# Expert weights by DMA from SyncE instead of a ScalarE copy, in a routed expert and attention kernel

## The chip, the cores and the metric

One core of a Trainium2 chip. The time is the device time of one execution in microseconds (us), and the kernel before takes 956.29 us, the median of three runs (955.94 to 957.88).

## What is computed

Three layers with residual sums, on 4 x 1024 tokens of 128 features in float32: half an expert layer, attention with 16 heads of 8 features, and again half an expert layer with the same weights.

```python
x = x + 0.5 * ffn(layernorm(x), Wr, br, W1, b1, W2, b2)
x = x + attn(layernorm(x), Wq, Wk, Wv, Wo, qn_w, kn_w)
x = x + 0.5 * ffn(layernorm(x), Wr, br, W1, b1, W2, b2)

def ffn(x, ...):                     # E = 8 experts, each token goes to its best 2
    scores = x @ Wr + br
    weights = softmax(scores of the best 2, the others -inf)
    for i in range(E):
        h = relu(x_chosen @ W1[i] + b1[i])      # 128 -> 512
        out += (h @ W2[i] + b2[i]) * weights[..., i]   # 512 -> 128
```

## The kernel before

The program is written by hand, engine by engine, with semaphores; there is no scheduler. Three stages follow each other: experts(0), attend, experts(1). In the prediction they are stage one, two and three.

**The expert stages.** A router picks two experts a token. GpSimd scatters each token's normalised row (scatter, L753) to a table in DRAM that is sorted by expert. The table is worked off in NST = 39 tiles of 256 rows, each belonging to one expert. Which rows and which expert tile n has is known at run time only: VectorE writes the row offset r_at and the weight offset w_at (assign, L961), in three groups of token tiles, so that the first tiles can begin before all tokens are routed. Stage one's groups start at tiles 0, 5 and 13, stage three's at 0, 9 and 17. N = 39 f + n counts tiles over both stages (f is 0 or 1).

**One tile.** SyncE gathers its rows (load, L654, into one of XSLOTS = 4 slots of xs). TensorE turns them (turn, L1333), VectorE copies them to xst and counts xst_full (L1005). TensorE multiplies by W1 in four chunks (L1360), ScalarE adds the bias and takes the relu (L1287), TensorE multiplies by W2 into one bank (L1373), ScalarE adds b2 into yt and counts yt_full (L1292). In the next tile's time TensorE turns yt back (back, L1342), VectorE copies it out (rows, L1007), and GpSimd sends it to its place in DRAM (send, L756). On TensorE the order in tile n is: turn(n+1), L1360 of n, back(n-1), the small products of other work, L1373 of n. In stage one the last 12 tiles carry the first batch's attention preparation beside them (PREFIX, which starts at tile 27).

**The weights of a tile.** All eight experts' weights lie in SBUF (weights[f]). Since the offset is known only at run time, fetch on ScalarE (L1271) loads w_at[n] to a register and copies 1029 columns to one of two slots of wbuf, after yt_full says that tile n-2 is finished with the slot. It counts w_full, for which TensorE waits before L1360. ScalarE issues fetch(n+1) between the last relu of tile n and its yt.

**SyncE.** Its queue is one list in program order; a wait in it holds all that is behind. In experts(f) it holds load(0..2) and then for every n: if n + 4 is the last group's first tile, the eight stores of zeros that close the experts' regions (blank_ends, L681, with a wait for the plan); load(n+3); and at the tiles of LOAD_AT (27 in stage one, 28 and 32 in stage three) a fetch of finished results for VectorE's combine (fetch, L668, which waits until enough results are out). The other fetches follow after the loop. load waits for the group's plan and scatter at a group's first tile, and otherwise for xst_full of tile n-4.

**VectorE.** It runs through the same tiles in order: turned(n+1), rows(n-1), then the routing, combines and preparation listed for this tile (BESIDE, PREFIX). combine (L982, its work is L988) waits for the fetch of its tokens. In stage one the first combines stand at tile 27, in stage three at tile 29.

**Between the stages.** ScalarE and SyncE wait for bias_in, with which VectorE says that the biases stand among the weights (place_biases, L1027, L1029). In stage two weights[f] and the memory of wbuf (arena) hold keys, queries and probabilities.

## Time and profile before

| | before |
|---|---|
| median of three runs | 956.29 us (955.94 to 957.88) |
| the profiled execution | 956.26 us, its span 954.4 us |
| mean granted TensorE clock in it | 0.974 of full speed |
| TensorE products, busy | 796.8 us (83%) |
| ScalarE, busy | 734.7 us (77%) |
| VectorE, busy | 472.5 us (50%) |
| GpSimd, busy | 338.4 us (35%) |
| memory traffic of the transfers | 52.77 MB, 55 GB/s over the span |

The page gives times from the start of the span. Busy time says what an engine did, not what the end waited for; for that there are the chain of work that ended last, followed back from the last instruction, and the lists of who waited for whom. SPq, POOLq and the like are an engine's own queue: the moments at which it issues.

### The profile page before, as it was taken

Reading aid. Unit: us, or ns where it says so; the run is one execution under the profiler, and the core shown is the slowest. Engines: PE = TensorE matmul, PEld = TensorE weight load, DVE = VectorE, ACT = ScalarE, POOL = GpSimd, SP = SyncE. Lnnn points to the kernel's source line nnn. Section 1 sums busy time; section 2 is a strip of 40 time slices with the busy share of each in tenths; the row PEclk is TensorE's granted clock in tenths of the full one; section 3 lists DMA queues with packets and bytes.
Section 4 is the critical chain, followed back from the end, with each engine's and each line's share of the span. In section 5 each row is a group of like instructions: output and inputs, shape, how many; then the busy total and the mean of one; then the engine's idle time right before and its main releaser. Section 6 shows DMA issues by size and latency. Waiting matters only on the chain.

```text
span 954.4 us, 16520 instructions
## 1 busy us (share of the span) xinstructions
PE 796.8 (83%) x5445; PEld 420.3 (44%) x5445; DVE 472.5 (50%) x1781; ACT 734.7 (77%) x987; POOL 338.4 (35%) x405
## 2 busy tenths in 40 slices
PE   3319969998777989898889888999889979999992
PEld 3308858876631222222222222232212258888881
DVE  5775712266756556532565455343523457522353
ACT  0016748875559998999899999999999946888881
POOL 2573677735530111010210001100371334776542
PEclk9999989999989999999999999999999979999996
DMA  8421332232011000000000000006011012432424
GB/s 247 102 81 49 93 96 87 81 103 82 9 48 45 2 1 1 1 2 1 1 2 1 2 1 1 2 1 177 23 54 38 21 37 58 117 104 79 153 79 132
DMA packets 65017, 52.77 MB, mean 55 GB/s; under 512 B 7766, under 2 KB 58759, under 8 KB 64928
## 3 DMA queue, kind: packets, MB, share of 16 engines
q1 hardware_dynamic: 55840, 34.72, 13.3%
q0 software_dynamic: 9088, 16.94, 5.4%
q8 instruction: 46, 0.75, 0.3%
q14 instruction: 43, 0.35, 0.1%
HBM read 29.56 MB, written 23.90 MB: 56 GB/s over the span
## 4 chain that ended last, share of the span: by engine, by line
PE 46%; ACT 21%; DVE 15%; issue 12%; POOL 4%; DMA 1%; ACTq 0%; POOLq 0%; DVEq 0%; SPq 0%
ACT arena L1314 21%; PE psum L1360 12%; PE psum L1373 11%; PE psum L1459 9%; PE psum L1445 3%; PE psum L1392 3%; POOL sorted_x L753 2%; PE psum L1421 2%; PE psum L1339 1%; PE psum L1348 1%; PE psum L1403 1%; DVE XN L852 1%; DVE oT L1035 1%; DVE X L988 1%; DVE stats L841 1%
## 5 line engine op out<-in xcount | busy, mean ns | idle before, releaser
L1314 ACT ACTIVATE arena<-psum 128x1024 f32<-128x1024 f32 x512 | 474.6, 1130 | 26.7 <-PE psum L1445 26.4
L1459 PE MATMUL psum<-arena,V 128*16 128x512 f32 x2048 | 271.9, 603 | 14.4 <-DVE oT L1035 13.8
L753 POOL DMA_INDIRECT sorted_x<-XN,dest x128 | 124.0, 969 | 168.1 <-DVE dest L916 130.6
L1287 ACT ACTIVATE arena<-psum,arena 128x256 f32<-128x256 f32 x312 | 138.3, 473 | 40.0 <-PE psum L1360 39.7
L1360 PE MATMUL psum<-arena 128*128 128x256 f32 x624 | 153.3, 390 | 1.7 <-ACT arena L1279 1.0
L1373 PE MATMUL psum<-arena 128*128 128x256 f32 x624 | 150.2, 384 | 0.0
L1445 PE MATMUL psum<-weights 32*128 32x512 f16 x1024 | 101.9, 388 | 44.0 <-ACT arena L1314 38.9
L761 POOL DMA_INDIRECT chosen_y<-own,y_at x108 | 105.7, 978 | 79.4 <-DVE own L1012 55.3
L1360 PEld LDWEIGHTS psum<-arena 128*128 128x128 f32 x624 | 115.8, 196 | 16.2 <-DVE arena L1005 2.4
L1373 PEld LDWEIGHTS psum<-arena 128*128 128x128 f32 x624 | 114.8, 194 | 13.7
L770 POOL TENSOR_TENSOR sq<-qk 128x256 f32<-128x256 f32 x32 | 19.8, 618 | 221.0 <-DVE V L1087 221.0
L1445 PEld LDWEIGHTS psum<-weights 32*128 32x128 f16 x1024 | 26.0, 91 | 161.5 <-ACT arena L1314 128.8
L1279 ACT ACTIVATE arena<-weights 128x1029 f32 x78 | 82.9, 1063 | 13.8 <-issue 13.8
L1292 ACT ACTIVATE arena<-psum,arena 128x256 f32<-128x256 f32 x78 | 36.9, 473 | 45.5 <-PE psum L1373 45.2
L1459 PEld LDWEIGHTS psum<-arena,V 128*16 128x16 f32 x2048 | 33.6, 94 | 75.8 <-issue 44.5
L780 POOL TENSOR_TENSOR qh<-qk,rs 128x256 f32<-128x256 f32 x32 | 20.2, 631 | 110.4 <-DVE stack L1076 83.1
L1339 PE MATMUL psum<-ident,xs 128*128 128x128 f32 x156 | 31.3, 284 | 29.4 <-DVE w_o L1249 18.8
L761 POOL DMA_INDIRECT chosen_y<-arena,y_at x48 | 46.9, 977 | 19.6 <-issue 11.5
L1267 ACT ACT_TABLE_LOAD x1 | 1.3, 1283 | 67.7 <-DVE weights L1029 67.7
L1002 DVE SCALAR_TENSOR_TENSOR y_at<-xs,code 128x2 int32<-128x2 f32 x78 | 17.5, 224 | 69.9 <-PE psum L1339 69.7
L1012 DVE COPY own<-psum 128x256 f32<-128x256 f32 x54 | 22.8, 423 | 54.9 <-PE psum L1348 54.9
L988 DVE SCALAR_TENSOR_TENSOR X<-weights,gate,X 128x128 f32<-128x128 f32 x128 | 42.8, 355 | 10.4 <-DMA weights<-chosen_y 8.1
(167 smaller groups left out, 766.5 us busy)
## 6 DMA issues: line engine op xcount, KB each, us to landing
xs<-sorted_x SPq DMA_DIRECT2D x78, 130.0 KB, 2.2
weights<-chosen_y SPq DMA_DIRECT2D x5, 1024.0 KB, 5.3
weights<-in_L_ffn_W_dram SPq DMA_DIRECT2D x2, 2048.0 KB, 8.9
weights<-in_L_ffn_W_dram SPq DMA_DIRECT2D x16, 256.0 KB, 6.4
sorted_x<-zeros SPq DMA_DIRECT2D x23, 130.0 KB, 2.6
sorted_x<-XN,dest POOLq DMA_INDIRECT x128, 2.3
weights<-chosen_y SPq DMA_DIRECT2D x1, 2048.0 KB, 8.4
chosen_y<-own,y_at POOLq DMA_INDIRECT x108, 2.3
```

Of the source, the lines that this page charges most:

```text
L753: pool.indirect_dma_start(xs_dram, bass.IndirectOffsetOnAxis(ap=dest[:, k, i:i + 1], axis=0), XN[:, i, :], None).then_inc(scattered[G.g], 16)
L761: pool.indirect_dma_start(y_dram, bass.IndirectOffsetOnAxis(ap=y_at[:, n, j:j + 1], axis=0), ys[N % YSLOTS][:, j, :], None, bounds_check=2 ...
L988: ins = dve.scalar_tensor_tensor(out=X[:, t, :], in0=chosen[f][:, at, k, :], scalar=gate[k][:, t:t + 1], in1=X[:, t, :], op0=ALU.mult, op1 ...
L1279: act.activation(wbuf[:, N % 2, 0:WUSED], weights[f][:, bass.ds(at, WUSED)], ACT.Copy)\
L1287: act.activation(hid[:, N % 2, c, :], bank[c][:, 0:ST], ACT.Relu, bias=wbuf[:, N % 2, B1_AT + c:B1_AT + c + 1]).then_inc(relu_done, 1)
L1292: act.activation(yt[:, N % 2, :], bank[6][:, 0:ST], ACT.Identity, bias=wbuf[:, N % 2, B2_AT:B2_AT + 1]).then_inc(yt_full, 1)
L1314: act.activation(probs[:, u % PSLOTS, :], psum[:, at:at + 2, :].rearrange("p b n -> p (b n)"), ACT.Exp, scale=UNSCALE).then_inc(exp_done, 1)
L1339: mm = pe.transpose(bank[4][:, j * P:(j + 1) * P], xs[:, N % XSLOTS, j, 0:D], ident[:, :])
L1360: pe.matmul(bank[c][:, 0:ST], wbuf[:, N % 2, c * P:(c + 1) * P], xst[:, N % 2, :], start=True, stop=True).then_inc(h_full, 1)
L1373: mm = pe.matmul(bank[6][:, 0:ST], wbuf[:, N % 2, W2_AT + c * D:W2_AT + (c + 1) * D], hid[:, N % 2, c, :], start=(c == 0), stop=(c == HC - 1))
L1445: mm = pe.matmul(bank[to], kT[b % 2][rows, g, c * P:(c + 1) * P], qT[b % 2][rows, g, half * 512:(half + 1) * 512], start=True, stop=True)
L1459: mm = pe.matmul(bank[6][32 * j:32 * j + VW, :], V[:, b % 2, c, 4 * g + j, :], probs[:, u % PSLOTS, j % 2 * 512:(j % 2 + 1) * 512], start= ...
```

## The change

The copy on ScalarE goes, and with it w_full. SyncE gets load_w(n), which does the same wait for the plan, loads w_at[n] to a register and starts a DMA from weights[f] to one of WSLOTS = 3 slots of wbuf; each slot has a semaphore of its own, for which TensorE and ScalarE wait. load_w(n) waits for yt_full of tile N-3. It stands in SyncE's list as load_w(0), load_w(1) behind load(0..2), and then load_w(n+2) behind load(n+3) in iteration n, ahead of a fetch. In load_w(0) SyncE waits for bias_in. VectorE's wait at the head of attend is for yt_full instead of w_full. wbuf grows by 1032 columns, and what follows it in arena moves up.

```diff
+WSLOTS = 3
...
-        wbuf = carve([P, 2, WSTEP])
+        wbuf = carve([P, WSLOTS, WSTEP])
...
-        w_full = sem("w_full")
+        w_in = [sem(f"w_in{k}") for k in range(WSLOTS)]
...
+                def load_w(n):
+
+                    N = f * NST + n
+                    if n == 0:
+                        sp.wait_ge(bias_in, f + 1)
+                        if f == 0:
+                            sp.wait_ge(w_loaded, 16 * LOADS_W)
+                    for G in PHASES[f * GROUPS:(f + 1) * GROUPS]:
+                        if n == G.first:
+                            sp.wait_ge(planned, G.ph + 1)
+                    if N >= WSLOTS:
+                        sp.wait_ge(yt_full, N - WSLOTS + 1)
+                    at = sp.value_load(w_at[0:1, n:n + 1], min_val=0, max_val=(E - 1) * WSTEP)
+                    sp.dma_start(wbuf[:, N % WSLOTS, 0:WUSED], weights[f][:, bass.ds(at, WUSED)])\
+                        .then_inc(w_in[N % WSLOTS], 16)
...
                 for n in range(XSLOTS - 1):
                     load(n)
+                for n in range(WSLOTS - 1):
+                    load_w(n)
                 for n in range(NST):
                     if n + XSLOTS == PHASES[f * GROUPS + GROUPS - 1].first:
                         blank_ends()
                     if n + XSLOTS - 1 < NST:
                         load(n + XSLOTS - 1)
+                    if n + WSLOTS - 1 < NST:
+                        load_w(n + WSLOTS - 1)
                     if n in LOAD_AT[f]:
                         fetch(LOAD_AT[f].index(n))
...
-                dve.wait_ge(w_full, NST)
+                dve.wait_ge(yt_full, NST)
...
-                def fetch(n):
-                    N = f * NST + n
-                    for G in PHASES[f * GROUPS:(f + 1) * GROUPS]:
-                        if n == G.first:
-                            act.wait_ge(planned, G.ph + 1)
-                    at = act.value_load(w_at[0:1, n:n + 1], min_val=0, max_val=(E - 1) * WSTEP)
-                    if N >= 2:
-                        act.wait_ge(yt_full, N - 1)
-                    act.activation(wbuf[:, N % 2, 0:WUSED], weights[f][:, bass.ds(at, WUSED)], ACT.Copy)\
-                        .then_inc(w_full, 1)
-
-                fetch(0)
                 for n in range(NST):
                     N = f * NST + n
+                    act.wait_ge(w_in[N % WSLOTS], 16 * (N // WSLOTS + 1))
                     for c in range(HC):
...
-                    if n + 1 < NST:
-                        fetch(n + 1)
...
-                    pe.wait_ge(w_full, N + 1)
+                    pe.wait_ge(w_in[N % WSLOTS], 16 * (N // WSLOTS + 1))
```

## Rows read from the trace of the kernel before

**Rows 1.** The page, chain that ended last: its shares of the span by line.
```profile
ACT arena L1314 21%; PE psum L1360 12%; PE psum L1373 11%; PE psum L1459 9%; PE psum L1445 3%; PE psum L1392 3%; POOL sorted_x L753 2%; PE psum L1421 2%; PE psum L1339 1%; PE psum L1348 1%; PE psum L1403 1%; DVE XN L852 1%; DVE oT L1035 1%;
```

**Rows 2.** The page, groups of instructions: busy us, mean ns, idle before and releaser.
```profile
L1279 ACT ACTIVATE arena<-weights 128x1029 f32 x78 | 82.9, 1063 | 13.8 <-issue 13.8
```

**Rows 3.** Timeline (start us, us, engine, line, operation), one steady tile of stage one.
```profile
172.76 0.47 ACT L1292 ACTIVATE arena<-psum,arena 128x256 f32<-128x256 f32 x1 [0.25 <-PE psum L1373]
172.77 1.89 PE L1360 MATMUL psum<-arena 128*128 128x256 f32 x8
...
174.72 1.89 PE L1373 MATMUL psum<-arena 128*128 128x256 f32 x8
...
175.34 1.06 ACT L1279 ACTIVATE arena<-weights 128x1029 f32 x1 [0.16 <-issue]
```

**Rows 4.** Whom TensorE waited for, 69 to 325: us, times, longest.
```profile
PE psum L1339 <- DMA xs<-sorted_x: 7.6, 2, 6.5
...
PE psum L1360 <- ACT arena L1279: 1.0, 1, 1.0
```

**Rows 5.** DMA issues (count, KB, us to landing); last row: chain that ended last.
```profile
xs<-sorted_x SPq DMA_DIRECT2D x78, 130.0 KB, 2.2
weights<-chosen_y SPq DMA_DIRECT2D x5, 1024.0 KB, 5.3
...
weights<-chosen_y SPq DMA_DIRECT2D x1, 2048.0 KB, 8.4
...
942.14 3.62 DMA weights<-chosen_y
```

**Rows 6.** Timeline, first tile of stage one.
```profile
67.50 0.17 DVE L1029 COPY weights<-bias_cols 128x8 f32<-128x8 f32 x1
...
70.44 3.75 PE L1360 MATMUL psum<-arena 128*128 128x256 f32 x8 [1.03 <-ACT arena L1279]
```

**Rows 7.** Timeline, first tile of stage three.
```profile
774.57 0.17 DVE L1029 COPY weights<-bias_cols 128x8 f32<-128x8 f32 x1
...
776.62 3.75 PE L1360 MATMUL psum<-arena 128*128 128x256 f32 x8 [0.63 <-DVE arena L1005]
```

**Rows 8.** Timeline and chain, tiles 8, 11 and 12 of stage one.
```profile
111.58 1.89 PE L1360 MATMUL psum<-arena 128*128 128x256 f32 x8
111.72 8.54 SPq L686 DMA_DIRECT2D sorted_x<-zeros  x8
...
124.49 1.89 PE L1360 MATMUL psum<-arena 128*128 128x256 f32 x8
...
129.09 2.34 DMA sorted_x<-XN,dest
...
132.21 2.62 DMA xs<-sorted_x
...
135.35 3.62 PE L1360 MATMUL psum<-arena 128*128 128x256 f32 x8
```

**Rows 9.** Timeline, tiles 12 and 15 of stage three, with SyncE's queue.
```profile
826.31 9.08 SPq L686 DMA_DIRECT2D sorted_x<-zeros  x8
...
830.81 1.89 PE L1360 MATMUL psum<-arena 128*128 128x256 f32 x8
...
836.29 4.08 SPq L666 DMA_DIRECT2D xs<-sorted_x  x2
...
842.50 1.96 PE L1360 MATMUL psum<-arena 128*128 128x256 f32 x8
```

**Rows 10.** Timeline, tile 27 of stage one, with SyncE's queue.
```profile
189.85 0.38 SPq L666 DMA_DIRECT2D xs<-sorted_x  x1
190.65 0.37 SPq L678 DMA_DIRECT2D weights<-chosen_y  x1
...
196.14 1.89 PE L1360 MATMUL psum<-arena 128*128 128x256 f32 x8
...
198.63 2.68 DVE L988 SCALAR_TENSOR_TENSOR X<-weights,gate,X 128x128 f32<-128x128 f32 x8
```

**Rows 11.** Timeline, VectorE's first combines of stage three (tile 29).
```profile
899.82 2.03 DVE L988 SCALAR_TENSOR_TENSOR X<-weights,gate,X 128x128 f32<-128x128 f32 x6
```

More of the change, by code:

```diff
@@ L1287, in experts @@
                         act.activation(hid[:, N % 2, c, :], bank[c][:, 0:ST], ACT.Relu,
-                                       bias=wbuf[:, N % 2, B1_AT + c:B1_AT + c + 1]).then_inc(relu_done, 1)
-                    if n + 1 < NST:
-                        fetch(n + 1)
+                                       bias=wbuf[:, N % WSLOTS, B1_AT + c:B1_AT + c + 1]).then_inc(relu_done, 1)
                     act.wait_ge(y_full, N + 1)
                     act.activation(yt[:, N % 2, :], bank[6][:, 0:ST], ACT.Identity,
-                                   bias=wbuf[:, N % 2, B2_AT:B2_AT + 1]).then_inc(yt_full, 1)
+                                   bias=wbuf[:, N % WSLOTS, B2_AT:B2_AT + 1]).then_inc(yt_full, 1)
                     if (f, n) in GATES:
@@ L1357, in experts @@
                     pe.wait_ge(xst_full, N + 1)
-                    pe.wait_ge(w_full, N + 1)
+                    pe.wait_ge(w_in[N % WSLOTS], 16 * (N // WSLOTS + 1))
                     for c in range(HC):
-                        pe.matmul(bank[c][:, 0:ST], wbuf[:, N % 2, c * P:(c + 1) * P], xst[:, N % 2, :],
+                        pe.matmul(bank[c][:, 0:ST], wbuf[:, N % WSLOTS, c * P:(c + 1) * P], xst[:, N % 2, :],
                                   start=True, stop=True).then_inc(h_full, 1)
@@ L1372, in experts @@
                         pe.wait_ge(relu_done, N * HC + c + 1)
-                        mm = pe.matmul(bank[6][:, 0:ST], wbuf[:, N % 2, W2_AT + c * D:W2_AT + (c + 1) * D],
+                        mm = pe.matmul(bank[6][:, 0:ST], wbuf[:, N % WSLOTS, W2_AT + c * D:W2_AT + (c + 1) * D],
                                        hid[:, N % 2, c, :], start=(c == 0), stop=(c == HC - 1))
```

## Prediction, before the changed kernel was run

> **What bounds the kernel now.** I read the chain of work that ended last first [rows 1]: of its 954.4 us, ScalarE's exponential of attention at L1314, which the change does not touch, carries 21%, and TensorE's two expert products (L1360, L1373) 12% and 11%. The copy at L1279 is not among its large parts, although it is 78 x 1.063 = 82.9 us of busy time [rows 2]. The steady tile shows why [rows 3]. TensorE's first product runs 172.77 to 174.66 and its second (L1373) 174.72 to 176.61; the copy lies beside the second (175.34 to 176.40) and ends before ScalarE's next input, the end of L1373, exists. The beat is 3.9 us (three tiles between 830.81 and 842.50 [rows 9]). I then asked whom TensorE waited for in the first expert stage (69 to 325 us) [rows 4]: for the copy once, 1.0 us, and for gathered rows 7.6 us. So of the 82.9 us about 1 us can come back directly. What is left to price is what the change asks of SyncE, whose queue sets when everything else lands.
>
> In what follows t_n is the start of tile n's L1360; stage one is the first expert layer, stage three the second one.
>
> **What is removed.** 78 copies and as many register loads on ScalarE: worth 1.0 us (the one wait), at the first tile of stage one, where a longer wait takes its place, below. Elsewhere 0, covered by TensorE's own products; were that cover gone, a tile could win no more than the 1.06 us of its copy.
>
> **What is added: one transfer.** 128 x 1029 x 4 bytes = 514.5 KB from SBUF to SBUF, an operation that no row of this trace shows. Nearest is a load of 512 KB that leaves SyncE at 942.14 and ends 3.62 us later [rows 5]. I take L = 3.6 us from issue to landing. The bounds are the 130 KB gather (2.2 us) below and the 1 MB load (5.3 us) above; less than 2.2 has no reason, as a quarter of the bytes takes that long. The Trainium skill, page "DMA: Bandwidth & Descriptors", section "Anatomy of one DMA", fits about 2.0 us plus bytes by 436 GB/s for a transfer that GpSimd issues; that estimate would be 3.2 us and the sum below would be 1.8 us smaller. The row decides, as it is of this kernel's own queue.
>
> **What is added: SyncE's part of a tile.** An issue with a register load in front costs SyncE 1.17 us where nothing holds it: eight stores of zeros stand within 8.54 us, (8.54 - 0.37) / 7 [rows 8]. From a semaphore to the issue behind it 0.78 us pass: the last scatter lands at 129.09 + 2.34 = 131.43 and the gather behind it leaves at 132.21 [rows 8]. Two issues a tile are 2.3 of 3.9 us, so SyncE does not become the bound by itself. In the steady state load_w(n+2) waits for yt of tile n-1, which ScalarE ends 0.46 us after t_n (172.76 + 0.47 against 172.77 [rows 3]), so it leaves at t_n + 1.2 and must have landed by t_n + 7.8: 6.6 us for a transfer of 3.6. This is free. VectorE's wait at the head of attention (yt_full for w_full) is free too: queued behind it is all of its attention work, but the row copy ahead of it has already waited for that tile.
>
> **What is moved: everything behind load_w on SyncE.** Before, SyncE ran up to four tiles ahead of TensorE, since a gather waits only for a slot of xs. Now every iteration holds a wait for yt, so SyncE enters iteration n+1 no earlier than t_n + 1.2. Steady gathers keep nearly three tiles of lead. Three kinds of place have no such lead, each in both stages.
>
> (a) First tile of stage one. bias_in comes at 67.50 + 0.17 = 67.67. load_w(0) leaves at 68.4, lands at 72.0; L1360 started at 70.44 [rows 6]. +1.6 us. VectorE's routing work and GpSimd's scatter hang on this tile's fills, so nothing later takes it back.
>
> (b) Last group of stage one. load_w(12) stands behind load(13), which waits for the scatter and leaves at 132.21; so w lands at 132.21 + 1.17 + 3.6 = 137.0, while L1360 of tile 12 started at 135.35 [rows 8]. +1.6 us. Tile 11 is late as well: the stores of zeros, which began at 111.72, now start behind yt of tile 7 at 111.58 + 1.2 + 1.17 = 113.9, load_w(11) leaves after them and a gather at about 124.4 and lands at 128.0 against 124.49. But TensorE then stood 6.5 us for the gather of tile 13 [rows 4], which hides these 3.5.
>
> (c) The first fetch of results in stage one stands behind load_w(29). It left at 190.65, 0.8 us after a gather; now it leaves at t_27 + 1.2 + 0.8 = t_27 + 2.0. Its 1 MB take 5.3 us and lie behind 514 KB just issued, for which I add 1.0: landed at t_27 + 8.3. VectorE's combine began at 198.63 = t_27 + 2.5 [rows 10]. A stall of 5.8 us. From this block on the chain runs through VectorE (layer norm, then the projections), so it stays, less some 0.4 for which it waited for TensorE anyway. +5.4 us.
>
> (d) First tile of stage three. bias_in at 774.57 + 0.17 = 774.74, issue at 775.5, landed at 779.1, against 776.62 [rows 7]. +2.5 us.
>
> (e) Last group of stage three. The stores of zeros began at 826.31, before t_12 = 830.81 [rows 9]; now load_w(14) leaves at t_12 + 1.2, the first store at + 2.4, the last, by the (9.08 - 0.37) / 7 = 1.24 us of this place, at + 11.1, load(16) at + 12.3, load_w(15) at + 13.5, landed at + 17.1. TensorE wants it at three beats, + 11.7. +5.4 us. After it load(17) waits for the zeros (it left at 836.29 + 4.08 - 0.37 = 840.0, 5.0 after the last store, so now about + 16.1), load_w(16) leaves at + 17.3 and lands at + 20.9, just ahead of its need at + 21.0.
>
> (f) First fetch of stage three, 2 MB, 8.4 us [rows 5], behind load_w(30): issued at t_28 + 2.0, landed, with the same 1.0, at t_28 + 11.4. The combine of the next tile's block wants it 2.5 us into that tile as in (c), at t_28 + 6.4, and began then without a wait (899.82, 2.03 us of work [rows 11]). VectorE is 5.0 us late; after the combines and 0.6 us of copies the rows of tile 31 come at about t_28 + 14.0, and L1360 of tile 31 starts at + 14.3 in place of + 11.7. Its blocks are shorter than a beat here, so it is paid once. +2.6 us.
>
> **Sum.** 1.6 + 1.6 + 5.4 + 2.5 + 5.4 + 2.6 = 19.1 us. The profiled execution took 956.26 us (span 954.4), the median of the three runs, 956.29, to 0.03. So 975.4 us. Each us of L moves (a), (b), (d), (e) by one and (c), (f) by about 0.3, together 4.6: L = 2.2 gives + 12.7, L = 5.3 gives + 26.9. The clock adds an unknown on both sides: after the 6.5 us of standing still in (b) the first product took 3.62 us instead of 1.89 [rows 3, 8]; with tile 11 late that pause is split, which may give back 1.7 us or a little more, while the new pause in (e), 5.4 us in two pieces, may cost as much. I set both to zero.
>
> The same section of the skill says that transfers wait on no semaphore and that the wait happens on the issuing sequencer before dispatch. By that rule a fetch behind a held load_w is held with it, which is my mechanism; the trace agrees, as eight stores pass in one group of 8.54 us with no gather between them.
>
> **Rivals.**
> A. The held queue costs less than I say: only the landings are paid, (a), (b), (d), and one of the larger three. 5.7 + 2.6 to 5.4, so 964.6 to 967.4. For it: VectorE has idle time in most tiles. Against it: the combines of rows 10 and 11 begin at once, with no reserve shown. Chance 0.18.
> B. The transfer is slow. With three buffers a beat is at least (1.2 + L) / 2, so from L = 6.6 us every tile pays. At L = 8.4, the 2 MB row, it is 4.8 us for 3.9, at some 60 of the 78 tiles: + 54, about 1,010 us. Reading and writing the same memory speaks for it, the 1 MB in 5.3 us against. Chance 0.07.
> C. The change does not do what it says: load_w comes only one tile ahead where SyncE is held elsewhere (a fetch whose results are not out). Each such tile costs up to a beat of 3.9 us, and three of them beside my sum give 987. Chance 0.04.
> D. All is covered: TensorE waits in (a) to (f) for other things. 955 to 958. Chance 0.06.
> E. Faster: the copy reads and writes 1029 columns beside L1373, and if that slows TensorE's reads, its end quickens every tile. To outweigh 19.1 us over 78 tiles it must give 0.245 us each; from 0.26 it would end below today's time. If it gave 0.3, the whole is 23.4 - 19.1 = 4.3 us faster, 952. Against it: L1360, with no copy beside it, takes the same 1.89 us as L1373 [rows 3]. Chance 0.05.
>
> **How the numbers follow.** The forecast, all six terms, has 0.60 and spans 969 to 983 (L = 2.2 to 5.3). The range of eight in ten takes in rival A and a little for the clock: 964 to 985, with 0.78. A measurement of this kernel can tell about 0.2% (1.9 us) from no change. Faster by over that 0.05 (E), within it 0.06 (D), slower 0.89 (forecast, A, B, C).
>
> **What would show it.** Groups by line: L1279 gone, ScalarE some 83 us less busy, and no gain by it. Issues: a new row of 78 transfers of 514 KB with the landing time L; a us off there is 4.6 us off in the sum. Whom TensorE waited for: new waits of L1360 on this transfer at tiles 0 and 12 of stage one and 0 and 15 of stage three, the last near 5 us. VectorE's L988 waits for a load near t_27 of stage one and t_29 of stage three. The steady beat stays 3.9. If L988 does not wait, (c) and (f) were wrong; if L1360 waits in every tile, B is right; if L1373 falls below 1.89 us, E.

## The result and the profile after

The changed kernel takes 979.38 us (median, 976.50 to 981.59) against 957.09 us (955.94 to 960.35) for the kernel before on the same chip: 1.0226 times, 95% interval 1.0188 to 1.0263, or 22.3 us slower. The profiled execution took 981.59 us (span 979.8, mean granted clock 0.964 against 0.974), so its span is 25.4 us longer than before's, 3 us more than the medians differ. The terms below are read from it.

Line numbers have moved: L1360 is now L1368 (first product), L1373 is L1381 (second), L988 is L1009 (VectorE's combine), L1005 is L1026 (VectorE's copy of gathered rows, which frees the first product), L1314 is L1322; L682 is the issue of weights, L667 of gathers, L695 of fetches of results, L703 of zeros.

From the page of the changed kernel: busy times, chain, groups, DMA issues.
```profile
PE 806.6 (82%) x5445; PEld 425.2 (43%) x5445; DVE 472.7 (48%) x1781; ACT 648.1 (66%) x909; POOL 339.1 (35%) x405
...
ACT arena L1322 21%; PE psum L1368 10%; PE psum L1381 9%; PE psum L1467 9%; PE psum L1453 3%; PE psum L1400 2%; POOL sorted_x L774 2%; DMA weights<-chosen_y 2%; PE psum L1429 2%; DVE X L1009 1%; PE psum L1411 1%; DMA arena<-weights 1%; DVE XN L873 1%; PE psum L1356 1%; PE psum L1347 1%
...
L1368 PE MATMUL psum<-arena 128*128 128x256 f32 x624 | 158.1, 399 | 9.4 <-DMA arena<-weights 9.3
L1381 PE MATMUL psum<-arena 128*128 128x256 f32 x624 | 152.1, 388 | 0.0
...
L1009 DVE SCALAR_TENSOR_TENSOR X<-weights,gate,X 128x128 f32<-128x128 f32 x128 | 42.8, 355 | 22.9 <-DMA weights<-chosen_y 20.6
...
arena<-weights SPq DMA_DIRECT2D x78, 514.5 KB, 3.3
xs<-sorted_x SPq DMA_DIRECT2D x78, 130.0 KB, 2.6
weights<-chosen_y SPq DMA_DIRECT2D x5, 1024.0 KB, 5.4
...
sorted_x<-zeros SPq DMA_DIRECT2D x23, 130.0 KB, 5.3
...
weights<-chosen_y SPq DMA_DIRECT2D x1, 2048.0 KB, 9.7
```
Against [rows 1, 2, 5]: L1279 is gone and ScalarE is 86.6 us less busy (734.7 before), and none of that is in the time. Two entries that were not in the page's list for the kernel before are there now, the weights' transfer and the fetch of results. The transfer lands after L = 3.3 us (I took 3.6); the landings that the trace has lie between 3.0 and 6.6 us, the long ones beside the fetches. Of the 9.4 us that the first product stood, 9.3 were for it. The transfers that share the DMA engines land later: gathers 2.6 us for 2.2, zeros 5.3 for 2.6, the 2 MB fetch 9.7 for 8.4.

Whom TensorE waited for in the changed kernel (us, times, longest), 60 to 340 us and then 770 to 980 us.
```profile
PE psum L1347 <- DVE arena L1026: 6.9, 3, 4.9
...
PE psum L1368 <- DMA arena<-weights: 5.2, 3, 2.1
PE psum L1347 <- DMA xs<-sorted_x: 4.9, 2, 2.5
```
```profile
PE psum L1368 <- DMA arena<-weights: 4.1, 2, 2.5
PE psum L1347 <- DVE arena L1026: 4.1, 2, 3.1
PE psum L1347 <- DMA xs<-sorted_x: 2.6, 1, 2.6
```
Waits for weights are five: at the first tile of each stage, at tiles 11 and 12 of stage one and at tile 15 of stage three, and nowhere in the steady part. The two waits for L1026, of 4.9 and 3.1 us, are the fetches of results: VectorE stood for them with its row copy queued behind.

Timeline of the changed kernel, first tile of stage one, the first fetch of stage one, and the zeros of stage three.
```profile
67.35 0.17 DVE L1050 COPY weights<-bias_cols 128x8 f32<-128x8 f32 x1
68.21 1.80 SPq L682 DMA_DIRECT2D arena<-weights  x2
...
71.40 3.75 PE L1368 MATMUL psum<-arena 128*128 128x256 f32 x8 [2.14 <-DMA arena<-weights]
...
82.32 3.57 PE L1381 MATMUL psum<-arena 128*128 128x256 f32 x8
...
201.44 0.50 SPq L682 DMA_DIRECT2D arena<-weights  x1
202.38 0.40 SPq L695 DMA_DIRECT2D weights<-chosen_y  x1
...
209.67 2.69 DVE L1009 SCALAR_TENSOR_TENSOR X<-weights,gate,X 128x128 f32<-128x128 f32 x8 [6.78 <-DMA weights<-chosen_y]
...
212.97 0.66 PE L1347 MATMUL psum<-ident,xs 128*128 128x128 f32 x2 [4.91 <-DVE arena L1026]
213.42 3.62 PE L1368 MATMUL psum<-arena 128*128 128x256 f32 x8
...
848.04 8.85 SPq L703 DMA_DIRECT2D sorted_x<-zeros  x8
...
857.66 0.40 SPq L667 DMA_DIRECT2D xs<-sorted_x  x1
...
858.76 0.51 SPq L682 DMA_DIRECT2D arena<-weights  x1
...
859.91 0.44 PE L1347 MATMUL psum<-ident,xs 128*128 128x128 f32 x2 [2.63 <-DMA xs<-sorted_x]
...
861.91 3.75 PE L1368 MATMUL psum<-arena 128*128 128x256 f32 x8 [1.56 <-DMA arena<-weights]
...
868.56 1.89 PE L1368 MATMUL psum<-arena 128*128 128x256 f32 x8
```
A product of 3.57 to 3.75 us in place of 1.89 follows each pause shown here (at the first tiles it did before, too [rows 6, 7]). The pause of 3.1 us at the 2 MB fetch has none: the product behind it takes 1.89. Granted clock and busy time of stretches of the changed kernel (us, busy us of each engine, clock, DMA share, GB/s):
```profile
82.00:88.00 6.00, 6.00 (x26) 4.92 (x25) 3.42 (x13) 1.83 (x5) 0.17 (x1) 0.72 0.10 27
213.00:221.00 8.00, 7.63 (x24) 5.70 (x25) 6.89 (x33) 2.37 (x5) 1.95 (x2) 0.64 0.11 33
322.00:327.00 5.00, 5.00 (x30) 1.00 (x28) 0.97 (x3) 3.55 (x4) 0.00 (x0) 0.74 0.00 0
370.00:378.00 8.00, 7.99 (x52) 2.31 (x53) 4.70 (x20) 3.42 (x4) 1.08 (x2) 0.63 0.01 2
861.00:870.00 9.00, 8.09 (x27) 6.70 (x28) 1.00 (x4) 3.11 (x7) 6.87 (x8) 0.65 0.69 228
```
In the kernel before, 82 to 88, 322 to 327 and 370 to 378 had a clock of 1.00. The shares between are stretches at half clock (1.2 GHz) beside full clock (2.4 GHz).

The start of the first product, tile by tile, is the ruler for everything below. It is read from the timelines of both kernels: how much later than before (us) it starts at some tiles, with the other kernels of this study beside it (minus is earlier). The columns are the tiles between which the steps lie.
```
                 stage one                          stage three
tile             0    2   13   28   30   38 |    0    3   13   16   28   31   38
before starts 70.4 83.3  142  200  211  259 |  777  794  835  846  893  905  932
changed        1.0  2.6  4.2  4.2 10.5 10.5 | 15.1 14.8 14.8 22.1 21.9 25.2 25.5
small_copy    -0.5 -0.9 -1.3 -1.3 -1.3  0.4 |  0.1  0.1  0.1  0.1 -0.2 -0.2 -0.3
late_start     0.7  2.5  3.3  3.5  3.5  3.5 |  3.9  3.9  3.9  3.9  3.7  3.7  3.7
nine_copies   10.3 10.2 10.5 10.6 10.6 10.6 | 13.3 13.3 13.2 13.5 13.3 13.3 13.3
waits_only    -0.7 -0.6 -0.3 -0.2  2.8  2.9 |  2.7  2.7  2.8  4.9  5.0  5.4  5.4
act_queue      1.4  2.4  0.9  3.0  3.0  3.0 |  5.9  5.9  6.8  7.3  7.1  9.0 10.1
tile0_copy    -0.6 -0.6  0.8  0.8  7.3  9.0 |  9.7  9.7  9.7 16.1 15.9 19.0 20.5
fetch_scalar   0.6  2.2  3.7  4.2  4.2  5.9 |  4.8  4.3  4.3 11.5 11.3 13.3 13.2
spread_zeros   1.0  1.0  2.4  2.4  8.6 10.3 | 13.2 12.8 12.8 17.1 16.9 19.8 20.4
single_zeros   0.5  1.7  3.2  3.2  9.9 11.6 | 13.8 13.6 25.1 27.2 27.1 30.0 31.2
mended         0.4  1.6 -0.5  0.9  0.9  2.3 |  4.9  4.9  4.9  9.5 10.8 17.1 17.4
mended_two    -0.7 -1.4 -1.6 -1.0 -0.9  0.7 |  0.7  0.7 12.9 13.7 13.5 16.3 16.2
split_zeros    0.0  1.6  3.3  3.7  3.8  5.5 |  5.8  5.8  5.8  6.2  5.9  8.0  7.9
```

### The profile page after: what moved, and what is told of

Same layout as the page of the kernel before. It is cut to its first block, busy times and chain, and to the rows that moved or that the text cites. A ratio compares the mean times of both kernels' runs of the same rounds, so it can differ in the third digit from the quotient of the medians.

```text
span 979.8 us, 16604 instructions
## 1 busy us (share of the span) xinstructions
PE 806.6 (82%) x5445; PEld 425.2 (43%) x5445; DVE 472.7 (48%) x1781; ACT 648.1 (66%) x909; POOL 339.1 (35%) x405
## 4 chain that ended last, share of the span: by engine, by line
PE 42%; ACT 21%; DVE 15%; issue 12%; DMA 4%; POOL 4%; SPq 2%; ACTq 0%; POOLq 0%; DVEq 0%
ACT arena L1322 21%; PE psum L1368 10%; PE psum L1381 9%; PE psum L1467 9%; PE psum L1453 3%; PE psum L1400 2%; POOL sorted_x L774 2%; DMA weights<-chosen_y 2%; PE psum L1429 2%; DVE X L1009 1%; PE psum L1411 1%; DMA arena<-weights 1%; DVE XN L873 1%; PE psum L1356 1%; PE psum L1347 1%
## 5 line engine op out<-in xcount | busy, mean ns | idle before, releaser
L1322 ACT ACTIVATE arena<-psum 128x1024 f32<-128x1024 f32 x512 | 474.7, 1130 | 29.6 <-PE psum L1453 29.4
L1297 ACT ACTIVATE arena<-psum,arena 128x256 f32<-128x256 f32 x312 | 134.4, 474 | 67.2 <-PE psum L1368 66.9
L1368 PE MATMUL psum<-arena 128*128 128x256 f32 x624 | 158.1, 399 | 9.4 <-DMA arena<-weights 9.3
L1381 PE MATMUL psum<-arena 128*128 128x256 f32 x624 | 152.1, 388 | 0.0
L1300 ACT ACTIVATE arena<-psum,arena 128x256 f32<-128x256 f32 x78 | 36.9, 473 | 141.8 <-PE psum L1381 141.8
L1368 PEld LDWEIGHTS psum<-arena 128*128 128x128 f32 x624 | 118.6, 200 | 25.3 <-issue 7.9
L1381 PEld LDWEIGHTS psum<-arena 128*128 128x128 f32 x624 | 116.1, 196 | 14.1
L1009 DVE SCALAR_TENSOR_TENSOR X<-weights,gate,X 128x128 f32<-128x128 f32 x128 | 42.8, 355 | 22.9 <-DMA weights<-chosen_y 20.6
L1056 DVE COPY oT<-psum 128x512 f32<-128x512 f32 x32 | 22.0, 688 | 51.6 <-PE psum L1467 50.6
```

The source lines that it names most:

```text
L1009: ins = dve.scalar_tensor_tensor(out=X[:, t, :], in0=chosen[f][:, at, k, :], scalar=gate[k][:, t:t + 1], in1=X[:, t, :], op0=ALU.mult, op1 ...
L1297: act.activation(hid[:, N % 2, c, :], bank[c][:, 0:ST], ACT.Relu, bias=wbuf[:, N % WSLOTS, B1_AT + c:B1_AT + c + 1]).then_inc(relu_done, 1)
L1300: act.activation(yt[:, N % 2, :], bank[6][:, 0:ST], ACT.Identity, bias=wbuf[:, N % WSLOTS, B2_AT:B2_AT + 1]).then_inc(yt_full, 1)
L1322: act.activation(probs[:, u % PSLOTS, :], psum[:, at:at + 2, :].rearrange("p b n -> p (b n)"), ACT.Exp, scale=UNSCALE).then_inc(exp_done, 1)
L1368: pe.matmul(bank[c][:, 0:ST], wbuf[:, N % WSLOTS, c * P:(c + 1) * P], xst[:, N % 2, :], start=True, stop=True).then_inc(h_full, 1)
L1381: mm = pe.matmul(bank[6][:, 0:ST], wbuf[:, N % WSLOTS, W2_AT + c * D:W2_AT + (c + 1) * D], hid[:, N % 2, c, :], start=(c == 0), stop=(c == ...
```

## The experiments

Theory: SyncE's queue is held by the waits of load_w and by what they are queued in front of, and each landing is paid where nothing has a lead. Main rival: the transfer itself, which takes DMA time and memory ports from the rest. The clock came in as a third suspect with the second row of the table.

**What the freed ScalarE is worth: small_copy.** The kernel before, with the copy cut to 8 columns. This leaves out the weights of every tile but two in each stage; products and waits stay.
```
-  act.activation(wbuf[:, N % 2, 0:WUSED], weights[f][:, bass.ds(at, WUSED)], ACT.Copy)\
+  used = WUSED if n < 2 else 8
+  act.activation(wbuf[:, N % 2, 0:used], weights[f][:, bass.ds(at, used)], ACT.Copy)\
```


> The kernel before with the copy cut to 8 of its 1029 columns, save for the first two tiles of each stage; the later tiles compute with stale weights. It shows what a free ScalarE is worth when nothing else is paid. Covered theory: the copy is off the path, the time is the same, 955 to 957.5. Rival E (the copy slows the products beside it): up to 22 us less, 935 to 950, with L1373 under 1.89 us.

Measured 955.97 us against 956.98, ratio 0.9984 (0.9972 to 0.9997). ScalarE's busy time fell to 671.5 us and the second product kept its 1.89 us. So the removal is worth about 1 us (interval 0.3 to 2.7), and no reading of the copy stood in TensorE's way (rival E). It is not the 1.0 us that I priced: the first two tiles of each stage keep their whole copy here, and the wait of 1.03 us at tile 0 is still there. That the two numbers agree is chance.

**The waits without the transfer: waits_only.** The kernel before keeps its copy; SyncE only waits where load_w would.
```
+  def hold(n):
+      N = f * NST + n
+      if n == 0:
+          sp.wait_ge(bias_in, f + 1)
+      if N >= 3:
+          sp.wait_ge(yt_full, N - 2)
...
+  if n + 2 < NST:
+      hold(n + 2)
```


> The kernel before, ScalarE copies and all, but with load_w's waits alone (bias_in, yt_full) at their places in SyncE's list, and no transfer. Held-queue theory: (c) with the fetch leaving 1.2 us sooner and no transfer ahead of it, + 3.4; (e) + 2.3, for the gather of tile 16; (f) + 0.6; no (a), (b), (d). 957 + 6.3 = 963.4, and up to 5 more if the clock falls as in the changed kernel. Transfer theory: 957, nothing is transferred.

Measured 963.45 us, ratio 1.0079 (1.0048 to 1.0110): 6.5 us slower with no transfer in it. The table puts them where the queue theory did: 3.0 us at the first fetch (tiles 28 to 30), 2.1 at the zeros of stage three, 0.4 at the 2 MB fetch. Holding the queue alone is some 6 of the 22 us; the rest needs the transfers too.

**The transfers without the held queue: act_queue.** load_w goes out from ScalarE's queue, behind the relus of its tile; SyncE's list is that of the kernel before.
```
+  act.activation(hid[...], ..., ACT.Relu, ...).then_inc(relu_done, 1)
+  if n + WSLOTS - 1 < NST:
+      load_w(n + WSLOTS - 1)
...
-  if n + WSLOTS - 1 < NST:
-      load_w(n + WSLOTS - 1)
```


> The same transfer of 514.5 KB into three buffers, but issued from ScalarE's own queue behind the last relu of each tile; SyncE's list is that of the kernel before. Held-queue theory (the loss is what waits behind load_w on SyncE): terms (b), (c), (e), (f) vanish, (a) and (d) stay, 0.6 + 1.7 us, and with a pause more or less of the clock 957 + 2 to 6, so 959 to 963. Transfer theory (the loss is the 514.5 KB themselves, their landing time and what they take from other transfers): the transfers are all there, so it stays near 979.

Measured 966.25 us, ratio 1.0103 (1.0050 to 1.0156): worse than the 959 to 963 of the queue theory, far from the 979 of the rival. The step between tiles 28 and 30 is gone, but one of 2.0 us came at tile 27: the fetch of 1 MB left at 191.94, the weights of that tile at 192.02, and TensorE waited 1.8 us for them. In stage three TensorE waited for weights 6.1 us in five waits. The longest, 3.4, is (d), at the first tile, where the queue theory kept 1.7; one of 1.6 stands at tile 29, beside the 2 MB fetch, and the others are 0.2 to 0.6. The issue stands behind the relus, with some 5 us of lead in place of 6.6, and ScalarE's own work of the first tile stands behind its first issues (10.8 us, the row of 780.61). TensorE at tile 27; whom it waited for, 770 to 965 us; and the timeline there:
```profile
199.10 1.97 PE L1363 MATMUL psum<-arena 128*128 128x256 f32 x8 [1.76 <-DMA arena<-weights]
...
PE psum L1363 <- DMA arena<-weights: 6.1, 5, 3.4
...
778.82 1.74 ACTq L1285 DMA_DIRECT2D arena<-weights  x2
780.61 0.32 ACT L1268 ACTIVATE e<-diff 128x16 f32<-128x16 f32 x2 [10.82 <-issue]
782.52 3.75 PE L1363 MATMUL psum<-arena 128*128 128x256 f32 x8 [3.38 <-DMA arena<-weights]
```
So 13.0 of the 22.3 us go away when SyncE's list is left alone; a landing at the first tiles, and weights that are late beside a large fetch, stay from this queue too. The two theories do not add up to the whole: 6.5 us by the waits alone and 9.3 by the transfers alone make 15.8.

**A late start alone: late_start and nine_copies.** In the changed kernel tile 1's second product took 3.57 us at 82.32. Is that the transfer, or the later start? Both kernels put ScalarE copies, with no transfer, ahead of tile 0 of the kernel before: one in each stage, or nine more in stage one only.
```
late_start:
+  if f:
+      act.wait_ge(yt_full, NST)
+  act.activation(wbuf[:, (f * NST + 1) % 2, 0:WUSED], weights[f][:, 0:WUSED], ACT.Copy)
   fetch(0)
nine_copies:
+  for k in range(0 if f else 9):
+      act.activation(wbuf[:, 1, 0:WUSED], weights[f][:, 0:WUSED], ACT.Copy).then_inc(idle, 1)
+      act.wait_ge(idle, k + 1)
   fetch(0)
```


> The kernel before with one more copy of 1029 columns on ScalarE ahead of tile 0's copy in each expert stage. It delays the first product by 1.06 us in either. Plain theory: + 2.1 us, 959.2, and the delay is the same at every later tile. Clock theory (a delay moves the work against the clock's pauses, so that half-speed stretches come and go): the delay changes by 1 to 3 us in steps at places that no transfer touches, above all in attention, and the total lies between + 0 and + 7.

Measured 960.07 us, ratio 1.0035 (1.0019 to 1.0052), 3.1 us for two delays, 0.7 us in stage one and 0.5 in stage three. Attention, the first place that the clock theory named, added nothing (3.5 at tile 38, 3.4 at the bias row). Timeline of late_start, tile 1:
```profile
81.69 0.66 PE L1419 MATMUL psum<-ident,XN 128*128 128x128 f32 x4 [1.31 <-DVE sc L1115]
82.18 3.46 PE L1376 MATMUL psum<-arena 128*128 128x256 f32 x8
```
The same product is slow at the same place with the copy still there, so the half clock can come without the transfer. That the later start brings it is not shown. spread_zeros runs the changed kernel's instructions up to here and starts tile 0 just as late (1.0 us), and its tile 2 is 1.0 us late, with no slow product; split_zeros starts tile 0 on time, and its tile 2 is 1.6 us late by such a product.

> The kernel before with nine more copies of 1029 columns on ScalarE ahead of the first tile of stage one, each waiting for the one before: no transfer, and by 9 x 1.16 us a delay of about 10.4 us, near the 10.5 us by which the changed kernel enters attention late. Clock theory: attention adds 1 to 3 us of its own, by a half-speed stretch that the kernel before does not have, as the changed kernel shows (2.6 us there, stretches at 322.9 and 370.7): 967.5 + 1 to 3. Transfer theory (the leftovers of the transfers slow attention): it adds nothing, 967.5.

Measured 969.03 us, ratio 1.0122 (1.0090 to 1.0154): 11.1 for a delay of 10.3. Stage one passes its 10.3 on unchanged, and attention, where nothing was edited, adds 2.7 by the first tile of stage three, as in the changed kernel (10.5 to 13.2 at the bias row). Granted clock of nine_copies in the two stretches shown above:
```profile
322.00:327.00 5.00, 5.00 (x30) 1.06 (x28) 0.97 (x3) 3.46 (x4) 0.00 (x0) 0.72 0.00 0
370.00:378.00 8.00, 7.90 (x49) 2.33 (x49) 4.66 (x21) 3.30 (x4) 1.08 (x2) 0.62 0.01 2
```
They are the changed kernel's, in the same microseconds. In these two profiles the growth in attention is clock, and it needs no transfer. The medians carry less of it: 11.1 us is 0.8 over the delay (interval 8.6 to 14.8). Nor does the delay settle it: spread_zeros enters attention 10.3 us late as well and adds 0.9.

**Tile 0 by a copy: tile0_copy.** The changed kernel, with tile 0 of each stage filled by ScalarE again (terms a and d).
```
-  for n in range(WSLOTS - 1):
-      load_w(n)
+  load_w(1)
...
+  act.activation(wbuf[:, f * NST % WSLOTS, 0:WUSED], weights[f][:, bass.ds(at, WUSED)], ACT.Copy)\
+      .then_inc(w_first, 1)
```


> The changed kernel, but the weights of tile 0 of each expert stage come by ScalarE's copy, as before; all other tiles by the transfer from SyncE. Landing theory for (a) and (d): the first products start 1.0 and 1.7 us sooner, 979.4 - 2.7 = 976.7; if the half-speed stretch in tile 1 of stage one was brought by the later start, 2.1 more go, 974.6. Rival (the first tile is set by VectorE and the transfer is beside it): no change, 979.4.

Measured 976.08 us against 957.54, ratio 1.0203 (1.0178 to 1.0227), 3.8 us less of a loss than the change (18.5 against 22.3). Tiles 0 and 2 are level with before, and the slow product at 82 us is gone, though mended and split_zeros, with the same copy, have it again (tile 2 in the table). The trace has a new half-clock stretch at tile 32 (232 us, 1.7 us; small_copy has one at that tile too), and the zeros cost 6.4.

**The first fetch from another queue: fetch_scalar.** The changed kernel, with the first fetch of each stage issued by ScalarE after tile 25 and tile 26.
```
-LOAD_AT = ((27, None, None, None), (28, 32, None, None))
+LOAD_AT = ((-1, None, None, None), (-1, 32, None, None))
...
+  if (f, n) in ((0, 25), (1, 26)):
+      fetch(0)
```


> The changed kernel, with the first fetch of results of each expert stage issued from ScalarE's queue behind yt of tile 25 (stage one) and tile 26 (stage three), where it waits for nothing of load_w. Held-queue theory for (c) and (f): both steps, 6.4 and 3.3 us, vanish: 979.4 - 9.7 = 969.7, up to 3 less if the half-speed stretches of attention go with the shift. Transfer theory (the combine is late since 514 KB go beside it): the bytes are the same, at most 1 us comes back at each, above 977.

Measured 970.17 us, ratio 1.0143 (1.0125 to 1.0161). Nothing is left of the 6.3 us between tiles 28 and 30. Timeline, VectorE's first combine:
```profile
202.66 2.69 DVE L1009 SCALAR_TENSOR_TENSOR X<-weights,gate,X 128x128 f32<-128x128 f32 x8 [0.21 <-DMA weights<-chosen_y]
```
6.78 us of waiting became 0.21, so term (c) is the fetch's place in the queue. That the total came so near the 969.7 of the queue theory is in part luck: attention gave back 3.4 us here (5.9 at tile 38, 2.5 at the bias row) where the changed kernel lost 2.7, and 1.7 us of half clock came at tile 32. The 2 MB fetch left earlier, but landed after 13.3 us: 2.0 of (f)'s 3.3 us stay, now by another wait, TensorE's for the weights of tile 29 (1.8 us), which landed after 8.5 us beside this fetch.

**The zeros in smaller parts: spread_zeros, mended, single_zeros.** The eight stores of stage three at two an iteration, tiles 10 to 13, in place of eight in a row.
```
+  if f == 1 and 0 <= n - 10 < 4:
+      blank_ends(2 * (n - 10), 2 * (n - 10) + 2)
```


> The changed kernel, with the eight stores of zeros of stage three spread, two behind the load_w of each of the iterations 10 to 13, in place of eight in a row ahead of load(16). Held-queue theory for (e): each iteration costs SyncE 4.8 of 3.9 us, so load_w(15) comes 3 to 4 us late on a lead of 3.3; TensorE waits 0 to 1 us there in place of the step of 7.1 us: 979.4 - 6 to 7, so 972.4 to 973.4. Rival (tile 15 is late because the bytes of the zeros fill the queue's rings, not because SyncE is held): the bytes are the same, the step stays above 4 us and the time above 976.

Measured 977.06 us, ratio 1.0214 (1.0197 to 1.0231): a miss. The step from tile 13 to 16 fell from 7.3 us to 4.2, not to nearly 0. Both numbers are what the rival had asked for (above 4 us, above 976), so this run does not decide between them. Its timeline:
```profile
836.81 0.52 SPq L682 DMA_DIRECT2D arena<-weights  x1
...
842.12 0.51 SPq L682 DMA_DIRECT2D arena<-weights  x1
...
847.39 0.50 SPq L682 DMA_DIRECT2D arena<-weights  x1
...
852.56 0.50 SPq L682 DMA_DIRECT2D arena<-weights  x1
853.80 1.87 SPq L704 DMA_DIRECT2D sorted_x<-zeros  x2
859.11 0.40 SPq L667 DMA_DIRECT2D xs<-sorted_x  x1
860.23 0.50 SPq L682 DMA_DIRECT2D arena<-weights  x1
```
Weights, two zeros and a gather take 5.3 us of SyncE against a beat of 3.9, four times over; then the gather of the last group waits for the zeros to land, and weights stand behind it. split_zeros, below, moves the same zeros and has 0.4 us left at this place, so their bytes alone do not make the step.

mended put all three edits together (tile 0, fetch, zeros) and set load_w ahead of the gather:
```
+  if n + WSLOTS - 1 < NST:
+      load_w(n + WSLOTS - 1)
   if n + XSLOTS - 1 < NST:
       load(n + XSLOTS - 1)
```


> All three at once, and load_w(n+2) ahead of load(n+3), so that load_w(12) does not stand behind the gather that waits for the scatter (b). Held-queue theory: all six terms are gone and the transfer itself costs nothing: 955 to 959, the time of the kernel before, not less, as ScalarE's 83 us were off the path. Rival (a free ScalarE pays once the queue is mended): under 955. Transfer theory: above 970.

Measured 970.74 us, ratio 1.0126 (1.0089 to 1.0162), where 955 to 959 was expected: a clear miss, and just above the 970 of the transfer theory. (The profiled execution, 973.55 us, is the slowest of four, the fastest 966.07.) Stage one is mended (0.9 us at tiles 28 and 30), and there the order did what it was meant to: at tile 12 TensorE no longer waits for weights, and tiles 2 to 13 take 2.1 us less than before, where the change takes 1.6 more. Stage three is not mended. Now the gathers are late behind the weights: TensorE, which did not wait for gathered rows in stage three before, waited for them (770 to 965 us: in total, times, longest)
```profile
PE psum L1379 <- DMA xs<-sorted_x: 7.4, 5, 3.3
```
So in stage three the order moved the wait. Its largest step there, 6.3 us at tiles 28 to 31, is the longest of these waits, beside the 2 MB fetch (landed after 13.1 us), and a product of 3.62 us behind it.

single_zeros asked whether it was SyncE's time or the zeros' bytes: one store an iteration, tiles 6 to 13.
```
-  if f == 1 and 0 <= n - 10 < 4:
-      blank_ends(2 * (n - 10), 2 * (n - 10) + 2)
+  if f == 1 and 0 <= n - 6 < 8:
+      blank_ends(n - 6, n - 5)
```


> The changed kernel, with the eight stores of zeros of the second expert stage one at a time behind the fetch of weights of tiles 6 to 13, in place of two at a time behind tiles 10 to 13. SyncE's time theory: with two stores an iteration of SyncE's list cost 5.3 us (weights left at 836.81, 842.12, 847.39, 852.56) against a beat of 3.9, so four of them gave back what the spreading had won; with one store it costs 1.17 x 2 + 1.3 = 3.6 us, less than a beat, so weights keep their lead: no wait of the first product for weights at tiles 13 to 16, the step of 4.2 us there falls below 1 us, and the kernel comes to 972 to 974 us. Bytes theory (the stores' 130 KB each beside 514.5 KB of weights make both land late): the bytes are the same, a step of 3 us or more stays, 975.5 us or more.

Measured 987.84 us against 959.00, ratio 1.0297 (1.0275 to 1.0318): the slowest kernel of the study. Both theories missed a wait, that of the zeros for the plan of their group (VectorE's, ready near the start of tile 10). At tile 6 it held SyncE:
```profile
821.97 0.50 SPq L682 DMA_DIRECT2D arena<-weights  x1
836.63 0.41 SPq L704 DMA_DIRECT2D sorted_x<-zeros  x1
```
14.7 us with no weights and no gathers, 11.5 of which TensorE saw (tiles 3 to 13). From tile 13 to 16, the place in question, 2.1 us were left of 7.3, between what the two theories asked for (below 1, and 3 or more).

**All together: mended_two and split_zeros.** mended_two is tile0_copy, fetch_scalar and single_zeros in SyncE's own order.

> The changed kernel with tile 0 of each stage filled by ScalarE's copy, the zeros of stage three one at a time (tiles 6 to 13), the first fetch of results of each stage from ScalarE's queue, and SyncE's order as in the change (gather, then weights). Queue theory: the steps that remain are 0.8 us at tile 13 of stage one, about 1 us at tile 15 of stage three, 1.9 us at the fetch of 2 MB, and 1 to 5 us of half clock at places that moved: 959 to 963 us. If the transfers themselves disturb the rest, the terms do not go away together and it stays above 965 us. Faster than the kernel before is expected by neither.

Measured 973.08 us, ratio 1.0152 (1.0118 to 1.0185), 10 us over what was expected, and above the 965 by which the transfers were to be blamed. It is the wait for the plan again (12.2 us between tiles 3 and 13); the rest was nearer level, with 0.7 us at the end of stage one, 0.8 from tile 13 to 16 and 2.8 at the 2 MB fetch. The last kernel puts the zeros behind the plan and halves SyncE's share of them:
```
+  if f == 1 and n in (10, 11, 12):                       # SyncE: two, one, one
+      blank_ends((0, 2, 3)[n - 10], (2, 3, 4)[n - 10])
...
+  if f == 1 and n in (9, 10, 11, 12):                    # ScalarE: one each
+      act.wait_ge(planned, 2 * GROUPS)
+      at = act.value_load(fill_at[0:1, n - 5:n - 4], min_val=0, max_val=E * CAP - ST)
+      act.dma_start(..., zeros[:, :, :]).then_inc(ends_in, 16)
```


> As the kernel mended_two, but the eight stores of zeros of stage three go out between tiles 10 and 12, where their plan is ready: four from SyncE's queue (two at tile 10, one each at 11 and 12) and four from ScalarE's, one each after the last activation of tiles 9 to 12. In mended_two the store put at tile 6 waited for the plan until 823.0 and held weights and gathers for 14 us: 11 to 12 us at tile 9. Queue theory: that step goes away, SyncE spends 1.2 x 2 + 1.2 us a tile, less than a beat, and the step at tiles 13 to 16 stays below 1.5 us; the fetch of 2 MB costs 2.5 us as in mended_two: 973.1 - 11.5 = 961.6, so 959 to 964 us. Rival, that the wait of 14 us covered a later one (SyncE and the transfers lack time between the plan, at tile 10, and the last group's gathers, wherever the stores stand): a step of 4 us or more at tiles 13 to 16, and 965 to 969 us.

Measured 964.12 us against 957.84, ratio 1.0062 (1.0043 to 1.0080), 0.1 us above the range of the queue theory and under the rival's 965. From tile 3 to 16 of stage three 0.4 us are left, where the rival wanted 4 or more. 76 of the 78 tiles still get their weights by the transfer, and all zeros and results still move. So of the 22.3 us that the change costs, 16.0 go away and 6.3 stay. The 16.0 are not all the queue's: the two copies at tile 0 are in them (tile0_copy: 3.8), and attention, which cost the changed kernel 2.7 us in its profile, cost this one 0.3. The kernel's profile, 7.9 us late at the last tile, places most of the 6.3 in two slow-clock stretches (1.6 us at tile 2, 1.7 near 230 us), in 1.7 us between tiles 2 and 13, and in 2.1 at the 2 MB fetch. The last is a transfer beside a large neighbour: the weights of tile 29, issued at 896.61, landed after 8.6 us in place of the median's 3.1, with that fetch under way, and TensorE stood for them:
```profile
arena<-weights SPq DMA_DIRECT2D x1, 514.5 KB, 8.6
...
905.29 1.97 PE L1404 MATMUL psum<-arena 128*128 128x256 f32 x8 [1.87 <-DMA arena<-weights]
```
split_zeros still does not beat the kernel before, as it has nothing to win but the 1 us of small_copy.

## Why the prediction came out as it did

The forecast was 975.4 us in 964 to 985; 979.4 is in the range, and the slower side was right. The 4 us that it lacked have one main name. Step by step, with the increments of the profiled execution:

- **Removed copy**: priced at 1.0 us, the wait at tile 0. The changed kernel waits 2.1 us there for the transfer instead, so nothing came back; small_copy's 1.0 us is another one.
- **L**: assumed 3.6 from the 512 KB row [rows 5]; 3.3 measured. The estimate from the Trainium skill, page "DMA: Bandwidth & Descriptors", section "Anatomy of one DMA", 3.2 us, was nearer than my row of a fetch from memory, which I ranked above it. With 3.3 the sum would have been 1.4 us smaller, further from the result.
- **(a) +1.6**: weights left at 68.21 and the product began 1.0 us late at 71.40, as L was shorter and the bias row 0.15 early; 0.6 from tile 1 on.
- **(b) +1.6**: 1.6 between tiles 2 and 13. It is 2.2 us at tile 12, where TensorE waited 2.0 for weights, less 0.6 that the clock gave back in tile 12's products (3.57 and 1.89 us for 3.62 and 2.37). mended_two, with the same instructions, has -0.1 here, as the first of these took 1.96.
- **(c) +5.4**: 6.3. The fetch left at 202.38, t_27 + 2.1 (said: 2.0). It took until 209.67, 7.3 us where I had 5.3 + 1.0, so VectorE stood 6.8 us (said: 5.8). The 5.3 is the median of five fetches; this one (issued at 190.65) had taken 6.5 in the kernel before, so behind the transfer it is 0.7 longer, and the rest of the miss is the wrong row. Tile 29 is 5.3 later, and 1.0 more comes at tile 30, after a product at half clock. waits_only finds 3.0 us of this without a transfer; fetch_scalar removes all of it.
- **(d) +2.5**: 1.7 to 1.9 (from 13.2 at the bias row to 15.1 and 14.8).
- **(e) +5.4**: 4.6 at tile 15 (862 against the 857.3 that its shift until then gives), then 2.6 more by tile 16 because the product took 3.75 us and the next 2.63. I named a clock cost at this very place and then set it against a gain of 1.7 us in (b), of which 0.6 came.
- **(f) +2.6**: 3.3; the fetch left at t_28 + 2.4 and held VectorE until t_28 + 12.1 (said: 2.0 and 11.4).
- **Steady beat**: unchanged at 3.9 us: the product after that of 868.56 begins at 872.46.

**The step that was mis-sized is the clock**, set to zero net. Without it the six terms measured 0.6 + 1.6 + 5.3 + 1.7 + 4.6 + 3.3 = 17.1 us, under my 19.1. On top came 2.1 at tile 1, 1.0 behind the fetch, 2.7 in attention and 2.6 at the zeros, 8.4 us, together 25.5 for a span longer by 25.4. Three of these four I had not named: I looked only at stretches next to my own stalls. late_start and nine_copies show that two of them, at tile 1 and in attention, need no transfer at all; what makes them come or stay away is not shown. The medians put the whole loss at 22.3 us, 3 less than this profile, so part of the 8.4 is this execution's own. So that the forecast is only 4 us off is in part luck: the clock is missing in it, the six terms were put 2.0 us too high, and the median is 3 under the profile.

The row of eight stores that I put beside the rule on held issues has no wait in it and tests nothing; waits_only, with 3.0 us lost at the first fetch by waits alone, is what bears the mechanism out.

The rivals: A (only landings) falls, since the fetches cost 6.3 and 3.3 us and fetch_scalar gives the first one back. B (a slow transfer) falls by the steady beat; single transfers did take 6.6 us, and 8.5 in fetch_scalar, beside the 2 MB fetch. C (one tile ahead only) did not occur: weights leave at t_n + 1.2 even beside the fetch (205.44 for tile 28's 204.21). D and E fall by the result and by small_copy.

What stays open: single clock terms. In attention alone the lateness changed by anything from -3.4 us (fetch_scalar) to +2.7 (the change). mended_two and split_zeros run the same instructions through stage one, and one profile of each differs there by 4.8 us (0.7 and 5.5 at tile 38), with half-clock stretches at 125 and 224 us in the one and at 83, 131, 141 and 230 us in the other. A clock term of 1 to 3 us read from one profile is therefore good for that execution; only the medians carry the total. Nor was it tried to issue the 2 MB fetch in halves, which might settle the 2 us that the weights beside it cost.

## What to carry to other kernels

Taking work off an engine that is done before its next input exists won 1 us at most here; what the replacement asks of the queue that paces everything else is the price. A wait put into a shared issue queue is paid by whatever stands behind it and has no lead, here stores and fetches that used to go out early, so look for the places where the queue had run ahead. Before spreading a burst over a queue, multiply it out: issues per beat by 1.2 us against the beat, and find the earliest time at which each part may start. A transfer with time to spare in the steady state can be late beside a large fetch, here 8.6 us for 3.1.

## What was unexpected

- **A delay is not passed on one to one in a profile.** 0.7 us at tile 0 became 2.5 at tile 2 (late_start), 10.3 became 13.3 through attention (nine_copies): half-clock stretches (0.62 to 0.74 granted) came where the clock had been 1.00, at tile 1 behind a pause of TensorE of 1.31 us. small_copy paused 1.49 us at that place and its product kept 1.89.
- **Small transfers suffer most from a large neighbour**: the 130 KB stores of zeros landed after 5.3 us in place of 2.6, while the median of the 1 MB fetches went from 5.3 to 5.4 (the one behind a transfer just issued took 7.3, and 6.5 before).
- **The other queue is no free place**: the 2 MB fetch, 9.7 us from SyncE's queue, landed after 13.3 us from ScalarE's in fetch_scalar, and the weights beside it after up to 8.5. It was issued 5.9 us earlier in its tiles there, so other transfers lie beside it, and the queue's own share in this is not shown.
